# Second attention of a two-block program: the pass over the row maxima interleaved with the probabilities of the group before, on one Trainium2 core

**Profiler page.** How to read it: one execution, slowest core, us unless ns; L and a number is a source line. 1 busy time by engine, 2 the same in 40 slices (tenths; PEclk the granted TensorE clock), 3 DMA queues, 4 the chain that set the end, 5 groups by cost and what they waited for, 6 DMA issues and landing times. The chain is left out here.

```text
span 736.7 us, 8573 instructions
## 1 busy us (share of the span) xinstructions
PE 643.9 (87%) x3252; PEld 468.3 (64%) x3252; DVE 459.8 (62%) x746; ACT 332.2 (45%) x486; POOL 97.2 (13%) x143
## 2 busy tenths in 40 slices
PE   4889999999999999785777989767768889999896
PEld 3657888888888888673334447744334457767674
DVE  3777544334644333688993356697976558874775
ACT  3574463233353233252006892421016875685960
POOL 2110000000000000432002550340004450000000
PEclk9999999999999999998999999989998999999999
DMA  7602322332222321000002010000000003032221
GB/s 269 243 1 86 129 85 86 99 112 69 105 86 86 99 100 28 1 1 0 1 4 90 1 58 1 0 1 0 4 4 2 30 15 115 29 101 87 71 87 57
DMA packets 14453, 45.05 MB, mean 61 GB/s; under 512 B 2888, under 2 KB 3400, under 8 KB 13904
## 3 DMA queue, kind: packets, MB, share of 16 engines
q1 hardware_dynamic: 14416, 44.57, 17.8%
HBM read 42.20 MB, written 2.10 MB: 60 GB/s over the span
## 5 line engine op out<-in xcount | busy, mean ns | idle before, releaser
L1293 PE MATMUL ps<-XTh,fwl 128*128 128x512 f32 x224 | 88.4, 395 | 0.0
L1292 PE MATMUL ps<-XTh,fwh 128*128 128x512 f32 x224 | 88.4, 395 | 0.0
L1294 PE MATMUL ps<-XTl,fwh 128*128 128x512 f32 x224 | 88.4, 395 | 0.0
L703 ACT ACTIVATE Pt<-ps 128x1024 f32<-128x1024 f32 (+1 forms) x96 | 77.0, 898 | 13.8 <-PE ps L1508 13.6
L814 DVE TENSOR_TENSOR fwl<-raw,fwh 128x1536 fp32r<-128x1536 f32 x28 | 49.2, 1756 | 43.9 <-ACT fwh L546 43.7
L536 POOL TENSOR_SCALAR_AFFINE_SELECT Pt<-Pt 128x256 f32<-128x256 f32 (+1 forms) x96 | 50.3, 534 | 164.7 <-ACT Pt L703 164.7
L1090 DVE TENSOR_REDUCE mtok<-ps 128x2 f32<-128x1024 f32 x64 | 66.7, 1084 | 2.6 <-PE ps L1467 1.9
L1037 DVE TENSOR_TENSOR hh<-sg,ps 128x512 f32<-128x512 f32 x28 | 19.2, 687 | 60.2 <-PE ps L1294 60.1
L1464 PE MATMUL ps<-Kop,Qop 128*128 128x384 f32 (+1 forms) x128 | 43.0, 418 | 13.6 <-DVE mtok L1095 5.3
L546 ACT ACTIVATE hhi<-hh 128x512 fp32r<-128x512 f32 x28 | 17.7, 633 | 82.2 <-DVE hh L1037 82.2
L546 ACT ACTIVATE fwh<-raw 128x1536 fp32r<-128x1536 f32 x28 | 41.6, 1486 | 25.0 <-PE ps L1294 25.0
(11 more groups left out here) (277 smaller groups left out, 1357.8 us busy)
## 6 DMA issues: line engine op xcount, KB each, us to landing
raw<-in_w_ffn SPq DMA_DIRECT2D x28, 768.0 KB, 4.3
raw<-in_w_moe SPq DMA_DIRECT2D x32, 256.0 KB, 2.6
raw<-in_w_qkv SPq DMA_DIRECT2D x5, 768.0 KB, 4.4
xT<-in_xT SPq DMA_DIRECT2D x2, 1024.0 KB, 8.9
xs<-in_x SPq DMA_DIRECT2D x2, 1024.0 KB, 10.2
raw<-in_w_o SPq DMA_DIRECT2D x4, 512.0 KB, 3.6
out<-xs SPq DMA_DIRECT2D x8, 256.0 KB, 2.5
bo<-in_bo SPq DMA_DIRECT2D x2, 256.0 KB, 6.2
```

Source lines behind the costliest of these rows:

```text
L703: nc.scalar.activation(out, src, ACT.Exp, scale=SCALE1).then_inc(s_p, 1)
L1292: mm(out, lh, rh, start=first, stop=False)
L1293: mm(out, ll, rh, start=False, stop=False)
L1294: return mm(out, lh, rl, start=False, stop=last)
```

**Old kernel.**

| what | before |
|---|---|
| time, median of 3 runs | 743.82 us (738.78 to 748.43) |
| the profiled execution | 738.44 us |
| its span in the profile | 736.7 us |
| TensorE matmul busy | 643.9 us (87%) |
| TensorE weight loads busy | 468.3 us (64%) |
| VectorE busy | 459.8 us (62%) |
| ScalarE busy | 332.2 us (45%) |
| GpSimd busy | 97.2 us (13%) |
| second attention, batch 0, about | 308 to 448 us of the span |
| second attention, batch 1, about | 466 to 606 us of the span |

**Reference program.**

```python
qkv = x @ w_qkv.T + b_qkv
...
q = apply_rope(q, 0)
k = apply_rope(k, 0)
k = jnp.repeat(k, GROUP, axis=1)
v = jnp.repeat(v, GROUP, axis=1)
scores = jnp.einsum('bhqd,bhkd->bhqk', q, k) / math.sqrt(HEAD_DIM)
...
scores = jnp.where(causal[None, None, :, :], scores, jnp.float32(-1e+20))
attn = jax.nn.softmax(scores, axis=-1)
out = jnp.einsum('bhqk,bhkd->bhqd', attn, v)
out = out.transpose(0, 2, 1, 3).reshape(bs, seq_len, d_model)
return out @ w_o.T + b_o
```

**Modification.** The pass over the maxima and the pass over the probabilities are no longer one after the other. The first 16 of the 44 remaining maxima units run alone (4 more are taken early, as before); each of the other 28 is placed behind one of the first 28 units of the probabilities. The maxima are transposed and moved in four groups of 4 pairs, not in two halves. PSUM is divided anew: banks 0 to 2 hold scores for the exponential, one bank each, banks 3 to 6 hold two units of maxima, and bank 7 holds the values' sums and the transposed maxima; when the maxima are done the exponentials go round six banks. An exponential now reads one bank, so there are 11 in a group and not 6. The rotation's product with the cosines moves from GpSimd to VectorE, and the sum of the rotation comes ahead of the copies into `Kop`. GpSimd's addition of the output bias waits for the first unit of maxima behind the early ones. The router's small steps in batch 1 get new places in the order, and TensorE no longer waits for them inside the pass. The diff, cut to its core:

```diff
...
+MAXSEQ = [(p, u) for p in range(PAIRS) for u in range(2 if p < EARLY else 3)]
+NMAX = len(MAXSEQ)
+ALONE = 16
+NEXP = 6 * NKV
+GP = PAIRS // 4
...
+MT_AFTER = [12 * (g + 1) - EARLY for g in range(4)]
...
+def max_bank(p, u):
+
+    return 4 + 2 * (p % 2) if p < EARLY and u == 2 else 3 + 2 * (MAXSEQ.index((p, u)) % 2)
+
+
+def place(v):
+
+    return v - ALONE
...
+EXP_OF = (2, 2, 2, 2, 2, 1)
+EXP_TO = tuple(sum(EXP_OF[:u]) for u in range(7))
+GEXP = EXP_TO[6]
...
+PV = 7
+ROUTE = 6
+
+
+def exp_banks():
+
+    banks, before, last = [], [], {}
+    for i in range(NEXP):
+        ring = (0, 1, 2) if i <= max(place(MT_AFTER[3]), NMAX - ALONE) + 1 else (0, 1, 2, 3, 4, 5)
+        for a in range(EXP_OF[i % 6]):
+            r0 = min(ring, key=lambda r: last.get(r, -1))
+            before.append(last.get(r0))
+            last[r0] = len(banks)
+            banks.append(r0)
+    return banks, before
...
-                for half in range(2):
-                    sp.wait_ge(s_mth, 2 * b + half + 1)
-                    sp.wait_ge(s_mtl, 2 * b + half + 1)
+                for g4 in range(4):
+                    sp.wait_ge(s_mth, 4 * b + g4 + 1)
+                    sp.wait_ge(s_mtl, 4 * b + g4 + 1)
                     for k, mt in enumerate((mTh, mTl)):
                         for s in range(2):
                             row = HR * s + 3 * HD + k
-                            dst = f32(Qop[row:row + 1, HP * half:HP * (half + 1), :]).rearrange(
+                            dst = f32(Qop[row:row + 1, GP * g4:GP * (g4 + 1), :]).rearrange(
                                 "o p (t q) -> o (p t) q", q=P)
-                            src = f32(mt[half][HP * T * s:HP * T * (s + 1), :])
-                            sp.dma_start(dst, src).then_inc(s_md[half], 16)
+                            src = f32(mt[g4 % 2][GP * T * s:GP * T * (s + 1), :])
+                            sp.dma_start(dst, src).then_inc(s_md[g4], 16)
...
-                    if t >= 2:
-                        pool.wait_ge(s_qhi, bt - 1)
-                        pool.wait_ge(s_qlo, bt - 1)
                     x = qkv[t % 2]
-                    nc.gpsimd.tensor_tensor(rope(rot[t % 2][:]), rope(x[:, 0:QK]), table(cosb, t),
-                                            ALU.mult).then_inc(s_cos, 1)
...
+                pool.wait_ge(s_mx, 3 * PAIRS * b + EARLY + 1)
...
+                def max_hi(i):
+
+                    for g4 in range(4):
+                        at = place(MT_AFTER[g4])
+                        if (at + 1 if at >= 0 else -1) == i:
+                            act.wait_ge(s_mt, 4 * b + g4 + 1)
+                            if g4 >= 2:
+                                act.wait_ge(s_md[g4 - 2], 64 * (b + 1))
+                            evac(mTh[g4 % 2][:], ps[0:2 * GP * T, PV, 0:P], s_mth)
...
-                        act.wait_ge(s_s2, n_u + 1)
-                        banks = 1 if u == 5 else 2
-                        r0 = 2 * (n_u % 3)
-                        src = ps[:, r0:r0 + banks, 0:UW[u] // banks]
-                        out = Pt[gg % 2][:, UO[u]:UO[u] + UW[u]].rearrange("p (a n) -> p a n", a=banks)
-                        nc.scalar.activation(out, src, ACT.Exp, scale=SCALE1).then_inc(s_p, 1)
+                        for a in range(EXP_OF[u]):
+                            n_u = GEXP * gg + EXP_TO[u] + a
+                            act.wait_ge(s_s2, b * NKV * GEXP + n_u + 1)
+                            w = UW[u] // EXP_OF[u]
+                            nc.scalar.activation(Pt[gg % 2][:, UO[u] + a * w:UO[u] + (a + 1) * w],
+                                                 ps[:, EXP_BANK[n_u], 0:w], ACT.Exp, scale=SCALE1).then_inc(s_p, 1)
+                        max_hi(6 * gg + u)
...
-                    step(nc.vector.tensor_tensor(rope(t2[:]), rope(x[:, 0:QK])[:, :, :, ::-1], table(sinb, t),
-                                                 ALU.mult))
+                    nc.vector.tensor_tensor(rope(t2[:]), rope(x[:, 0:QK])[:, :, :, ::-1], table(sinb, t), ALU.mult)
+                    if t >= 2:
+                        dve.wait_ge(s_qhi, bt - 1)
+                    nc.vector.tensor_tensor(rope(r[:]), rope(x[:, 0:QK]), table(cosb, t), ALU.mult).then_inc(s_cos, 1)
+                    dve.wait_ge(s_cos, bt + 1)
+                    nc.vector.tensor_tensor(r[:], r[:], t2[:], ALU.add).then_inc(s_rot, 1)
                     if t:
                         k_operands(t - 1)
-                    dve.wait_ge(s_cos, bt + 1)
-                    nc.vector.tensor_tensor(r[:], r[:], t2[:], ALU.add).then_inc(s_rot, 1)
...
+                for v in range(ALONE):
+                    maxima(*MAXSEQ[v])
+                    max_lo(v)
...
+                for i in range(NEXP):
+                    v = ALONE + i
+                    if v < NMAX:
+                        maxima(*MAXSEQ[v])
+                    max_lo(v)
+                    done, r = i // 6 - 1, i % 6
+                    if done >= 0 and r == OUT_AT:
+                        out_tokens(done)
+                    if done >= 0 and r == OUT_AT + 1:
+                        out_normed(done)
+                    if done % 2 and done > 0 and r == OUT_AT + 2:
+                        out_features(done // 2)
...
+                def max_rows(v):
+
+                    for g4 in range(4):
+                        if MT_AFTER[g4] == v:
+                            pe.wait_ge(s_mx, 3 * (b * PAIRS + GP * (g4 + 1)))
+                            pe.wait_ge(s_oe, b * NKV + max(place(v), 0) // 6)
+                            nc.tensor.transpose(ps[0:2 * GP * T, PV, 0:P],
+                                                mtok[:, g4].rearrange("p s h t -> p (s h t)"), ident[:]).then_inc(s_mt, 1)
+
+                for v in range(ALONE):
+                    max_scores(*MAXSEQ[v])
+                    max_rows(v)
...
+                        r0 = EXP_BANK[n_u]
+                        if EXP_BEFORE[n_u] is not None:
+                            pe.wait_ge(s_p, b * NKV * GEXP + EXP_BEFORE[n_u] + 1)
+                        elif r0 >= 3:
+                            pe.wait_ge(s_mx, 3 * PAIRS * (b + 1))
+                        if u < 4:
+                            mm(ps[:, r0, 0:S - kt * P], lhsT, Qop[:, 4 * G + 2 * (u % 2) + a, kt * P:S], start=True,
+                               stop=True).then_inc(s_s2, 1)
...
-                    if gg == 0:
-                        pe.wait_ge(s_mx, 3 * PAIRS * (b + 1))
-                    if gg % (NKV // 2) == 0:
-
-                        half = gg // (NKV // 2)
-                        pe.wait_ge(s_md[half], 64 * (b + 1))
+                    if gg % 2 == 0:
+                        pe.wait_ge(s_md[gg // 2], 64 * (b + 1))
                     for u in range(6):
-                        if gg == 0 and u == 2:
-                            pe.wait_ge(s_mtl, 2 * b + 2)
-                        if b and u == 2 and gg == 2:
-                            pe.wait_ge(s_ratr, 1)
-                        if b and u == 2 and gg == 4:
-                            pe.wait_ge(s_sel, 1)
+                        v = ALONE + 6 * gg + u
                         scores(gg, u)
-                        if b and u == 5 and gg == 1:
-                            ratio_sums(0, 5)
-                        if b and u == 5 and gg == 3:
-                            rank_rows(0, 5)
-                        if u == 2:
-                            if gg:
-                                for kt in range(T):
-                                    values(gg - 1, kt)
-
-                pe.wait_ge(s_p, 6 * NKV * (b + 1))
+                        if u == 2 and gg:
+                            for kt in range(T):
+                                values(gg - 1, kt)
+                        if v < NMAX:
+                            max_scores(*MAXSEQ[v])
+                        max_rows(v)
...
```

More of the change, by code:

```diff
@@ L131, in max_unit @@
     return 3 * p + u
+MAXSEQ = [(p, u) for p in range(PAIRS) for u in range(2 if p < EARLY else 3)]
[11 more added lines that the diff above has]
+GEXP = EXP_TO[6]
+assert all(place(v) < 0 or place(v) % 6 in (3, 4, 5) for v in MT_AFTER)
+PV = 7
[10 more added lines that the diff above has]
+    return banks, before
+EXP_BANK, EXP_BEFORE = exp_banks()
+OUT_AT = 3
+R_STRENGTH, R_RATIO, R_EXP, R_RANK = 33, 39, 42, 45
 def split_chunks():
@@ L238, in post_ln_layers @@
             ("ob0", [P, S // 32, 32], F32), ("ob1", [P, S // 32, 32], F32), ("nrm0", [P, S // 32, 32], F32),
-            ("nrm1", [P, S // 32, 32], F32), ("mtok", [P, 2, 2, HP, T], F32),
-            ("mTh0", [2 * HP * T, P], F32R), ("mTh1", [2 * HP * T, P], F32R), ("mTl0", [2 * HP * T, P], F32R),
-            ("mTl1", [2 * HP * T, P], F32R), ("OT", [P, S], F32), ("orec", [P, 16], F32),
+            ("nrm1", [P, S // 32, 32], F32), ("mtok", [P, 4, 2, GP, T], F32),
+            ("mTh0", [2 * GP * T, P], F32R), ("mTh1", [2 * GP * T, P], F32R), ("mTl0", [2 * GP * T, P], F32R),
```

(121 more changed lines are left out.)

6 lines of the change are left out of this document (1 added, 5 removed).

**Effect.** New time over old: 0.9582, so faster.

| | before | after |
|---|---|---|
| median of 10 runs | 747.09 us (737.84 to 751.89) | 713.13 us (708.62 to 718.11) |
| the profiled execution | 738.44 us | 708.22 us |
| its span | 736.7 us | 706.5 us |

The ratio of the times is 0.9582, with a 95% interval of 0.9536 to 0.9627: the kernel is about 4% faster, by 34 us between the medians. Where a ratio stands in this document, the slowest runs of the kernel before (over 1.5% above its fastest) are left out of it, so it can lie nearer to 1 than the medians do.

What follows compares the result with a forecast made beforehand. It took VectorE to bound the maxima pass and TensorE the probabilities pass. Interleaving at 9 us and the rotation at 4 us a batch summed to 26 us over both batches: 718 us, 8 times in 10 between 705 and 735 us.

Steps and rivals of the forecast that it cites:

- Interleaving, the main cause: Maxima and probabilities passes: TensorE's idle time beside VectorE's maxima gets filled, 90 us for 98 to 100, counted 9 us a batch.
- the mixed step: Passes: a unit of maxima plus one of probabilities takes 1.9 us of TensorE; 28 such steps take 53 us.
- none of TensorE's work goes away: Both passes of a batch: TensorE keeps all its work; only its idle time in the maxima pass can be filled.
- The 16 units alone: Start of the passes: 16 maxima units run without probabilities, forecast at 17 us.
- the rest: End of the passes: 20 steps of probabilities without maxima, forecast at 20 us.
- a few microseconds at the switch: Between the two passes: moving the rows per group hides a few microseconds.
- The rotation: Ahead of the maxima: three VectorE operations of 0.8 us replace a 4 us chain; 1.6 us less per tile, 4 us a batch.
- The way to slower: Mixed steps: TensorE waits for ScalarE, VectorE or row transfers in each, 2.5 us a step, 17 us more a batch, 752 us.

**Why the prediction was right in the time and wrong in one of its two reasons.**

The prediction was 718 us, in a range of 705 to 735 us, against 713.13 us measured. It counted 26 us less, 9 us a batch from interleaving the two passes and 4 us a batch from moving the rotation's product to VectorE. In the profiles the passes became 24.8 us shorter over both batches (18 forecast), the stage ahead of them 13.2 us (8 forecast), and the end of the kernel 7.1 us longer (nothing forecast). So both terms were too small, the loss at the end hid part of that, and that the time came so close is in part luck.

**Interleaving, the main cause: right, and sized too small.** The prediction said that the maxima pass is bound by VectorE, that TensorE's idle time in it can be filled with the work of the probabilities, and that no other engine becomes the limit. With everything else of the change kept but the two passes run one after the other, the kernel took 735.4 us, 22.3 us more than the 713.13 us of the changed kernel, and the two passes went back from 86.7 and 92.2 us to 98.9 and 104.7 us (99.5 and 104.2 us before the change). So the interleaving saves about 12.4 us a batch, not 9. The mis-sized term is the mixed step, a unit of maxima and a unit of probabilities together: 1.9 us predicted, 44.8 / 28 = 1.60 us measured. The two shares of TensorE that it was put together from were too large. The maxima pass was divided by 48 units though 4 of them are taken early; with 44 units in 47.2 us one takes 1.07 us and not 1.04, which changes little. TensorE's 46.41 us of busy time between the old maxima pass and the output projection held transposes for the projection (1.97 us) and the last product with the values (2.36 us); without these it is 42.1 / 48 = 0.88 us a step. With 35.77 / 44 = 0.81 us for a unit of maxima that makes 1.69 us and not 1.9, and in the mixed steps the two pack a little closer still. The prediction also said that none of TensorE's work goes away. Its matmuls don't, but its busy time does: in the passes of batch 1 it fell from 84.50 to 77.89 us, more than the idle time did (19.7 to 14.3 us). The 16 units alone were forecast at 17 us and took 16.6; the rest, forecast at 20 us, took 25.3 us, and those same transposes and products are in it.

**Rows in four groups, "a few microseconds at the switch": not shown.** With the groups kept and the passes apart, the passes took 98.9 us where the old kernel took 99.5 us. TensorE idled 2.7 us less there, but its clock was granted a little lower (0.97 against 0.98).

**The rotation: the wrong reason, and by itself worth less than forecast.** The step that failed is the reading of a mean. The sum of the rotation on VectorE had a mean of 1794 ns, and the prediction put that down to GpSimd's product with the cosines running beside it. But the mean stood for three sums of 0.82 to 0.88 us and one of 4.65 us. The sum waits for that product to be done, so the two don't run side by side; beside the slow sum GpSimd was adding the output bias to a whole tile (4.49 us). TensorE then waited 6.11 us for the maxima queued on VectorE behind that sum, and its clock was granted at 0.63 for the 5.3 us that followed. In the changed kernel the wait is 2.31 us and the clock behind it was 1.00.

The main cause of the shorter stage is a single line of the change that the prediction gave no term: that addition now waits until the first unit of maxima behind the early ones is done. With that line alone taken out, the kernel took 723.76 us, 10.6 us more, and the stage ahead of the maxima 46.3 us in batch 0, as long as before the change (46.2 us). In the old kernel the line alone shortened the stage from 46.2 to 42.4 us and from 45.7 to 39.9 us, though the time of that kernel as a whole (ratio 0.9973, 0.9906 to 1.0040) doesn't show it clearly. With the product put back on GpSimd instead, and the sum behind the copies into `Kop` again, the kernel took 716.16 us, 3.0 us more, in a range that overlaps that of the changed kernel, and the stage 2.3 and 2.6 us more, of which 1.2 and 1.1 us are idle time of TensorE. The two effects don't simply add: with the addition early, moving the product gained nothing in batch 0 (46.3 against 46.2 us) and 0.9 us in batch 1; why is not shown.

The Trainium skill has the rule behind this collision, on the page "SBUF — State Buffer", in "Who interferes with whom": a VectorE instruction with two SBUF inputs contends with a GpSimd instruction that reads SBUF. The same page of the Trainium skill adds, in "Summary: rules for kernel authors", that the second of the two to issue is blocked until the first finishes. The trace agrees: the sum took 4.65 us (5.01 us with the line taken out) where it started 0.52 us (0.75 us) into the addition, and ended 0.68 us (0.69 us) behind it; it took 0.82 us without it. "Who interferes with whom" in the Trainium skill also says that on trn2 a `tensor_reduce` never contends. The trace agrees there too: the maxima are such reductions, out of PSUM, and those that now run beside the addition take 1.23 and 0.95 us (of 1024 and of 768 columns), the same as in the old kernel, where nothing ran beside them on GpSimd.

**The way to slower: not there.** The prediction feared a mixed step of 2.5 us, with TensorE stopped in each by ScalarE, VectorE or the transfers of rows. The mixed steps kept TensorE busy for 40.37 of 44.80 us.

**The end of the kernel.** In the profiles the part behind the attention is 7.1 us longer after the change. My first reason was the router, whose steps come later in the new order; with them moved earlier the kernel took 716.15 us and this part still 126.5 us. The kernel before, profiled a second time, shows 127.4 us there, with stretches of the clock at 1.2 GHz, one of them behind the same wait of 2.3 us as in the changed kernel. In all other profiles of these kernels it takes 124.6 to 127.4 us; the 120.0 us of the first profile were the exception. So 5.9 of the 7.1 us are busy time of TensorE, which varies with the clock in the old kernel too. The other 1.2 us are idle time and do go with the new order: TensorE idles 12.1 to 12.3 us there in the three profiles with the old order and 13.4 to 14.1 us in the five with the new one, where its wait for the gate's logits is 0.3 us before and 2.8 us after. Why that wait grew is not shown. That the medians, 747.09 and 713.13 us, differ by more than the two profiled spans (30.2 us) fits a first profile of before at a high clock.

**What to carry to other kernels.**

Where two passes follow each other and different engines bind them, add up one engine's work over both, without the ends that belong to neither, before interleaving them: here 0.81 and 0.88 us of TensorE come within 6% of the measured step of 1.60 us. Take busy time as an upper bound of the work in it: packed closer, the same matmuls of two passes were busy for 6.6 us less. Before a mean carries a prediction, read the single instructions behind it: one of 4.65 us among three of 0.8 us was a collision with a neighbour, and moving the neighbour was worth 10.6 us where the new place of the product and the sum was worth 3.0 us, within the spread of the runs. And profile the kernel before twice when a stage that the change doesn't touch seems to differ.

**What the runs showed of the hardware.**

- GpSimd can lose as well as VectorE. Its copy into `Vs` took 0.286 us before; in the changed kernel it takes 0.949 us, as it starts 0.03 us after a product of two SBUF operands on VectorE (0.83 us) and ends 0.15 us behind it.
- The same 10 us of work and the same wait of 2.3 us were followed by a granted clock of 1.00 over 10 us in one execution of the kernel before and of 0.57 over 12 us in another; in the changed kernel it was 0.50 over 10 us, with TensorE busy in all of them. The times vary with such draws: twelve executions of the changed kernel range from a span of 706.5 us at a mean clock of 0.980 to 716.4 us at 0.963.
- Waits of 6.1 to 6.5 us ahead of the maxima were followed by a granted clock of 0.50 to 0.68 over the next 5.5 us in six cases of six. Waits of 2.3 us at the same place were followed by 0.69 to 0.73 in four cases and by 1.00 in six.
